# A two-layer graph network on one core: the loops of all engines with four groups per turn in place of two

## The chip, the cores and the metric

One core of a Trainium2 chip. The metric is device time in microseconds (us) of one execution; lower is better. Each engine (PE, DVE, ACT, POOL, SP) runs its own stream of instructions, and the streams meet at semaphores.

## The reference, cut to what matters

N = 6250 nodes with 128 features, E = 100000 edges sorted by `dst`.

```python
# layer 0: relational, R = 32 relations over B = 8 bases
W_rel = einsum('rb,bdf->rdf', w_comp, weight)
agg   = segment_sum(x[src] * norm, etype * N + dst)      # (R, N, 128)
h     = relu(einsum('rnd,rdf->nf', agg, W_rel) + h_bias + x @ loop_weight)
x     = layernorm(x + h)
# layer 1: an MLP on the edges, two batch norms over all edges, mean by dst
e = (x[dst] - x[src]) @ theta.T + x[src] @ phi.T
e = relu(bn(e, g0, b0))
e = relu(bn(e @ fc1.T, g1, b1))
agg = segment_sum(e, dst) / max(count(dst), 1)
x   = layernorm(x + relu(agg + x))
```

## The kernel before, in words

The kernel is written for each engine by hand, with semaphores taken and given (`take`, L53, waits for a count and takes it back). The edges are cut into NG = 49 groups of 2048: 4 chunks (k = 0 to 3) of 4 tiles of 128 edges. The nodes are cut into NBU = 13 units of 512. The passes follow one another:

- **messages** (about 75 to 1005 us): POOL gathers the rows of `x` by `src`, one DMA instruction for each tile (L563), in code that is written out for all 49 groups and isn't a loop of the program. PE multiplies, ACT and DVE scale, and `add_messages` adds into the accumulator `ACC`.
- **nodes** (about 1020 to 1130 us): `residual0`, the statistics of the layer norm, and `split_a` with `node_tables`, which write the tables `atab` and `btab` that the edges read.
- **edge features** (about 1132 to 2109 us): POOL gathers rows of `btab` (L581, written out as well), SP loads windows of `atab` (`load_windows`), PE forms the edge features in `edge_features`, and ACT writes them to DRAM (`spill`).
- **second product** (about 2131 to 2315 us): SP loads a group of `spill` of 1 MB into one of two stage buffers (`load_e`, L520), ACT applies the first batch norm and its relu (`relu_e`, L930), PE multiplies (`second_product`), DVE takes the moments of the second batch norm. A stage buffer is given back by PE.
- **sum of edges**, or pass 3 (about 2338 to 2716 us): the same loads, relu by chunk (L941), PE multiplies again (L794, L798 in `second_again`), ACT does the second relu (L950), POOL makes one-hot rows of `dst` (`one_hots`, L598), PE sums the edges of a chunk by node window into one of two PSUM banks (L813 in `sum_edges`), and DVE adds that bank to `ACC` (`add_sums`, L1083).
- **result** (about 2716 to 2799 us): `turn_sums`, `residual1`, layer norm, `result`, `store_out`.

In `add_sums` DVE reads the chunk's window from `bounds` (L383), takes the token that its last addition is over (`added`), gives a bank back (`seg_free`, L1081), waits for the next bank (`seg_ready`) and adds. PE may not begin L813 of a chunk before it has a `seg_free`; one is given ahead of the loop. DVE therefore gives the bank for a chunk while PE is one chunk ahead of it. Behind the addition each engine compares the chunk's reach with a bound and skips code for further windows (`further_windows`, L415 and L416), which these inputs don't need in pass 3; that code stands in the loop all the same.

All loops over the groups and over the node units go through one helper, `by_pairs` (L354 to L361): the bodies of the first two items and that of the last are written out, and a loop of the program (`Fori`, L358) runs over the pairs between. Two bodies per turn, since the buffers alternate: `h` and `s` are the parity of the item, `use` is the number of earlier uses of its buffer. With 49 groups a loop makes 23 turns and so jumps back 22 times; with 13 units it makes 5 turns and jumps back 4 times. The callers:

- SP: `store_tables` L482, `load_windows` L509, `load_e` L524 (twice), `store_out` L540
- POOL: `keep` L573, `one_hots` L600
- PE: `add_messages`, `turn_sums` (twice), `node_tables`, `edge_features`, `second_product`, `sum_edges`
- ACT: `copy_z`, `copy_sums`, `copy_b`, `store_e`, `relu_e`, `relu_e2`
- DVE: `add_messages` L1169, `residual0` L1227, `split_a` L1256, `edge_features` L1308, `second_moments` L1343, `sum_edges` L1375, `residual1` L1391, `result` L1398

Two of the passes exist in a wide and a narrow form (`by_width`, L395): `If(w >= 1)` at L397 and `If(w < 1)` at L399. These inputs take the narrow form, so the engine jumps forward over the whole wide loop between its compare at L397 and its compare at L399. In the built program these jumps pass over 658 and 479 instructions on DVE, 1174 and 1100 on PE, 343 on SP (a matmul of f32 counted as four, of bf16 as two).

Of the kernel before, what the change touches and what calls it, by code (L numbers as in the profile page):

```python
# [73 lines left out]
def gnn_kernel(nc, x, src, dst, etype, norm, weight, w_comp, loop_w, h_bias,  # L74
# [4 lines left out]
    NW = (N + TNODES - 1) // TNODES  # L79
# [3 lines left out]
    NBU = (NW + WPB - 1) // WPB  # L83
    NWP = NBU * WPB
    NG = (E + GROUP - 1) // GROUP
# [7 lines left out]
    LASTC = E - (NCH - 1) * CHUNK  # L93
    ZW = B * TWIN
    EVEN, ODD = NG - NG // 2, NG // 2
    assert NG % 2 == 1 and NBU % 2 == 1 and NW % 2 == 1
    assert 0 < LASTC <= CHUNK and NR * TPR == NT and FULLR == NR - 1 == WHOLE + 1 and LEDGE and NW > (NBU - 1) * WPB
    assert TPC * TPR == 2 * TPG and NC == NG // 2 + 1 and NR == (NC - 1) * TPC + 2
    assert TPC * R == P and NW == NG
# [9 lines left out]
    with ctx:  # L109
# [243 lines left out]

        def by_pairs(eng, n, body):  # L354

            body(0, 0, 0)
            body(1, 1, 0)
            with eng.Fori(1, n // 2) as i:  # L358
                body(2 * i, 0, i)
                body(2 * i + 1, 1, i)  # L360
            body(n - 1, 0, n // 2)  # L361

        def first_use(use):
# [61 lines left out]
        def _(sp):  # L425
# [48 lines left out]
            def store_tables(u, s, use):  # L474
# [5 lines left out]
                sp.dma_start(atab[rows_u, :].rearrange("(w p) n -> p w n", p=P),  # L480
                             ast[:, s, :, :, :].rearrange("p w a d -> p w (a d)")).then_inc(ast_out[s], 16)
            by_pairs(sp, NBU, store_tables)  # L482
            for o in (ast_out, bst_out):
                sp.wait_ge(o[0], 16 * (NBU - NBU // 2))
# [8 lines left out]
            def load_windows(wide_chunks):  # L493
                def one(g, h, use):
                    for k in range(CPG):
                        if k == CPG // 2 and not last(g, NG):
                            load_digits(g + 1, 1 - h)
                        reach = reach_of(sp, CPG * g + k)
                        base = least_dst(sp, reach)
                        take(sp, aw_free)  # L500
                        sp.dma_start(aw[0:WIN, k, :, :].rearrange("p a d -> p (a d)"), atab[bass.ds(base, WIN), :]).then_inc(aw_in[k], 16)

                        def further(i):
                            take(sp, awx_free)
                            at_w = nc.s_assert_within(base + i * WIN, 0, N - 1, skip_runtime_bounds_check_because="no window starts past the greatest dst")
                            sp.dma_start(awx[0:WIN].rearrange("p a d -> p (a d)"), atab[bass.ds(at_w, WIN), :]).then_inc(awx_in, 16)
                        if wide_chunks:
                            further_windows(sp, reach, further)
                by_pairs(sp, NG, one)  # L509
# [11 lines left out]
            for _ in range(2):  # L521
                take(sp, st_free, 2)
                sp.sem_inc(st_free, 2)
                by_pairs(sp, NG, load_e)  # L524
# [895 lines left out]
```

## Time and profile before

| | us |
|---|---|
| median of 3 runs | 2802.09 (2799.45 to 2804.02) |
| profiled execution, its own time | 2801.35 |
| its span | 2799.4 |

| engine | busy us | share of the span |
|---|---|---|
| PE | 2142.6 | 77% |
| POOL | 1869.0 | 67% |
| DVE | 1196.9 | 43% |
| ACT | 691.9 | 25% |

The shares are means over passes with different limits, so they are read by stretches. A row of instructions gives a count, the busy time and the mean duration; the idle time in front of them stands behind the bar, with what ended it. Names that end in q (DVEq, PEq) are the sequencer of an engine: compares, register moves, jumps and semaphores, which aren't counted as busy. L56 is the line in `take` that takes the count back, right behind its wait; an idle time that ends there was one for a semaphore.

### The profile page before, as it was taken

To read this page: it belongs to the slowest core of one execution; us is meant where nothing else is said; L and a number is where in the kernel's file an instruction comes from. 1 tells how busy PE (TensorE), PEld (TensorE's weight loads), DVE (VectorE), ACT (ScalarE), POOL (GpSimd) and SP (SyncE) were. 2 spreads that over 40 slices of the span, in tenths; PEclk is the share of its full clock that TensorE was granted. 3 is DMA by queue.
4 is the path that set the end of the run, shared out by engine and by line. 5 is a ranking of instruction groups with operands and counts; after the bars stand their busy time and mean duration, and the time that the engine had idled before them with its cause. 6 is when DMAs were issued, how large, how long until landed. Compare 5 with 4: busy or idle time off the path is not lost. (4 is left out here: it accounts for less than half of the span.)

```text
span 2799.4 us, 48564 instructions
## 1 busy us (share of the span) xinstructions
PE 2142.6 (77%) x11161; PEld 1675.1 (60%) x11162; DVE 1196.9 (43%) x3288; ACT 691.9 (25%) x997; POOL 1869.0 (67%) x2429
## 2 busy tenths in 40 slices
PE   3777767677776755688888888888887997999991
PEld 3766767666676745455555545555553336999980
DVE  4544443434344446444444444444445772111116
ACT  3211111111111122111111111111113555666650
POOL 6777777777777721677777777777771006999970
PEclk9988888888888877555555555555557998999995
DMA  6222222222222203333333333333335773333321
GB/s 141 68 67 67 60 67 68 67 60 67 67 67 60 56 17 98 111 110 126 112 124 111 125 111 124 112 123 115 120 118 204 283 280 113 130 135 133 135 90 46
DMA packets 120508, 300.24 MB, mean 107 GB/s; under 512 B 34397, under 2 KB 71282, under 8 KB 101632
## 3 DMA queue, kind: packets, MB, share of 16 engines
q1 hardware_dynamic: 63216, 145.36, 15.7%
q0 software_dynamic: 50176, 102.86, 14.2%
q10 hardware_dynamic: 7056, 51.38, 4.5%
q14 instruction: 43, 0.35, 0.0%
q8 instruction: 17, 0.28, 0.0%
HBM read 235.97 MB, written 63.51 MB: 107 GB/s over the span
## 5 line engine op out<-in xcount | busy, mean ns | idle before, releaser
L563 POOL DMA_INDIRECT G<-in_x,srcT x784 | 746.0, 951 | 252.5 <-issue 180.4
L581 POOL DMA_INDIRECT G<-btab,srcT x784 | 739.7, 943 | 248.7 <-issue 179.8
L654 PE MATMUL PS<-BIG,G 128*128 128x192 f32 x1568 | 363.3, 385 | 277.2 <-PEq L56 274.0
L739 PE MATMUL PS<-ident,G 128*128 128x128 f32 x1568 | 400.1, 437 | 183.8 <-PEq L56 162.2
L654 PEld LDWEIGHTS PS<-BIG,G 128*128 128x128 f32 x1568 | 304.1, 223 | 310.0 <-issue 308.8
L739 PEld LDWEIGHTS PS<-ident,G 128*128 128x128 f32 x1568 | 348.4, 327 | 200.5 <-issue 200.1
L1278 DVE TENSOR_SCALAR ohT<-PS,node_col 80x512 bf16<-80x512 f32 x196 | 146.4, 747 | 531.1 <-DVEq L56 531.1
L598 POOL TENSOR_SCALAR BIG<-iota_w,BIG 128x80 f32<-128x80 f32 x784 | 360.7, 481 | 18.2 <-POOLq L56 14.9
L859 ACT ACTIVATE BIG<-PS 128x768 f32<-128x768 f32 x196 | 158.8, 810 | 776.3 <-ACTq L56 776.3
L908 ACT ACTIVATE BIG<-PS 128x512 f32<-128x512 f32 x196 | 117.0, 597 | 875.3 <-ACTq L56 875.3
L663 PE MATMUL PS<-BIG 128*128 128x192 f32 x1568 | 330.1, 373 | 0.0
L1101 DVE SCALAR_TENSOR_TENSOR BIG<-PS,dst0T,BIG 128x192 f32<-128x192 f32 x784 | 323.0, 414 | 9.4 <-ACTq L858 2.7
L663 PEld LDWEIGHTS PS<-BIG 128*128 128x128 f32 x1568 | 320.7, 229 | 0.0
L1110 DVE TENSOR_TENSOR ACC<-ACC,PS 128x24 f32 x784 | 134.5, 172 | 354.3 <-DVEq L56 354.2
L747 PE MATMUL PS<-ohT,BIG 80*128 80x512 bf16 x588 | 284.1, 621 | 0.0
L798 PEld LDWEIGHTS PS<-fc1sT,G 128*128 128x128 f32 x1568 | 207.5, 192 | 5.7
L798 PE MATMUL PS<-fc1sT,G 128*128 128x128 f32 x1568 | 207.7, 275 | 0.0
L813 PE MATMUL PS<-BIG 128*128 128x80 f32 x1568 | 199.7, 270 | 1.4 <-PEq L56 1.4
L1083 DVE TENSOR_TENSOR ACC<-ACC,PS 128x80 f32 x196 | 46.8, 239 | 344.2 <-DVEq L56 344.2
L778 PE MATMUL PS<-G,fc1T 128*128 128x512 f32 x392 | 175.7, 602 | 23.7 <-PEq L56 23.7
L813 PEld LDWEIGHTS PS<-BIG 128*128 128x128 f32 x1568 | 190.9, 192 | 1.8 <-issue 1.7
L941 ACT ACTIVATE G<-BIG,small 128x512 f32<-128x512 f32 x196 | 158.0, 808 | 131.4 <-DMA BIG<-spill 122.8
(169 smaller groups left out, 1764.7 us busy)
## 6 DMA issues: line engine op xcount, KB each, us to landing
BIG<-spill SPq DMA_DIRECT2D x98, 1024.0 KB, 4.8
spill<-BIG ACTq DMA_DIRECT2D x49, 1024.0 KB, 4.5
G<-in_x,srcT POOLq DMA_INDIRECT x784, 2.5
G<-btab,srcT POOLq DMA_INDIRECT x784, 2.5
typ_i<-in_edge_type SPq DMA_DIRECT2D x97, 128.0 KB
BIG<-atab SPq DMA_DIRECT2D x196, 60.0 KB, 1.9
atab<-BIG SPq DMA_DIRECT2D x13, 384.0 KB, 2.6
btab<-bst SPq DMA_DIRECT2D x13, 256.0 KB, 2.3
```

The lines of the kernel that those rows point to most:

```text
L563: nc.gpsimd.indirect_dma_start(out=G[:, g % 2, t, :], out_offset=None, in_=x, in_offset=bass.IndirectOffsetOnAxis(ap=srcT[:, TPG * g + t:T ...
L581: nc.gpsimd.indirect_dma_start(out=G[:, g % 2, t, :], out_offset=None, in_=btab[:, :], in_offset=bass.IndirectOffsetOnAxis(ap=srcT[:, TPG ...
L598: ins = nc.gpsimd.tensor_scalar(oh3[:, k, q, :], iota_w[:, 0:WIN], dst_g[:, h, t:t + 1], None, ALU.is_equal)
L654: mm = pe.matmul(PS[:, 2 * c + q // 2, (q % 2) * ZW:(q % 2 + 1) * ZW], G[:, h, TPC * k + q, :], soh[:, p, TPC * c + q, :, :].rearrange("p ...
L663: mm = pe.matmul(PS[:, 4 + p, 0:TPP * TWIN], basis[:, b, :], zs[:, p, :, b, :], start=(b == 0), stop=(b == B - 1), skip_group_check=True)
L739: pe.matmul(PS[:, 2 + k, q * TILE:(q + 1) * TILE], G[:, h, TPC * k + q, :], ident[:, :], start=(q == 0), stop=False, skip_group_check=True)
L747: mm = pe.matmul(PS[:, 2 + k, :], aw[0:WIN, k, a, :], ohT[0:WIN, k % 2, :], start=False, stop=(a == 2), skip_group_check=True)
L778: pe.matmul(PS[:, CPG * h + k, :], fc1T[:, :], hot[:, h, k * CHUNK:(k + 1) * CHUNK], start=True, stop=True).then_inc(e2_ready, 1)
L798: mm = pe.matmul(PS[:, k, q * D:(q + 1) * D], hot[:, h, t * TILE:(t + 1) * TILE], fc1sT[:, :], start=False, stop=(q == TPC - 1), skip_grou ...
L813: mm = pe.matmul(PS[:, 4 + k % 2, 0:WIN], R2[:, k, q, :], oh3[:, k, q, :], start=(q == 0), stop=(q == TPC - 1))
L859: act.activation(zs[:, p, TPC * c:TPC * (c + 1), :, :].rearrange("p (a q) k n -> p a (q k n)", a=2), PS[:, 2 * c:2 * c + 2, 0:2 * ZW], ACT ...
L1101: ins = dve.scalar_tensor_tensor(out=soh[:, p, j, :, :], in0=over(steps0, B, TWIN), scalar=dst0T[:, bass.ds(t, 1)], in1=each(coefs[:, bass ...
```

## The change

`by_pairs` writes out the bodies of the first four items in place of two, and its loop runs over four items per turn in place of two. The last item stays written out (49 and 13 both leave a remainder of 1 by 4, which is now asserted). The items keep their order, their parity and their `use` on every engine. With 49 groups a loop makes 11 turns and jumps back 10 times; with 13 units it makes 2 turns and jumps back once. The gathers of POOL don't go through `by_pairs` and are untouched.

```diff
-    assert NG % 2 == 1 and NBU % 2 == 1 and NW % 2 == 1
+    assert NG % 4 == 1 and NBU % 4 == 1 and NW % 2 == 1
...
         def by_pairs(eng, n, body):
 
-            body(0, 0, 0)
-            body(1, 1, 0)
-            with eng.Fori(1, n // 2) as i:
-                body(2 * i, 0, i)
-                body(2 * i + 1, 1, i)
+            for i in range(4):
+                body(i, i % 2, i // 2)
+            with eng.Fori(1, n // 4) as j:
+                for i in range(4):
+                    body(4 * j + i, i % 2, 2 * j + i // 2)
             body(n - 1, 0, n // 2)
```

One turn of a loop holds so many instructions, counted in the built programs with the skipped code of further windows, and a matmul of f32 as four, of bf16 as two:

| engine, loop | before | after |
|---|---|---|
| DVE `add_messages` | 216 | 429 |
| DVE `edge_features` | 85 | 167 |
| DVE `sum_edges` (pass 3) | 280 | 558 |
| DVE `residual0`, `split_a`, `residual1` | 37, 60, 49 | 71, 117, 95 |
| PE `add_messages` | 355 | 707 |
| PE `edge_features` | 305 | 607 |
| PE `sum_edges` (pass 3) | 525 | 1047 |
| any loop of ACT, SP or POOL, at most | 69 | 136 |

What the order is on SP, in the first `load_e` loop (BIG holds the stage buffers). Before:

```order
L520 DMA BIG<-spill 128x2048 x2
L358 UNCONDITIONAL_BRANCH
L520 ISA
L520 DMA BIG<-spill 128x2048
L520 ISA
L520 DMA BIG<-spill 128x2048
L358 REGISTER_ALU
L358 COMPARE_AND_BRANCH
```

With the change:

```order
L520 DMA BIG<-spill 128x2048 x4
L358 UNCONDITIONAL_BRANCH
L520 ISA
L520 DMA BIG<-spill 128x2048
L520 ISA
L520 DMA BIG<-spill 128x2048
L520 ISA
L520 DMA BIG<-spill 128x2048
L520 ISA
L520 DMA BIG<-spill 128x2048
L358 REGISTER_ALU
L358 COMPARE_AND_BRANCH
```

Nothing has moved between the transfers; one register addition and one compare with its jump now stand behind four of them in place of two.

The end of the pass-3 loop on DVE, the last body's skipped code for further windows and then the jump (ohx are one-hot rows, ACC<-ACC,PS an addition to the accumulator); the rows read the same before and with the change:

```order
L1088 TENSOR_SCALAR ohx<-iota_w,win_off,dstT 128x80
L1094 ISA
L1094 TENSOR_TENSOR ACC<-ACC,PS 128x80
L416 ISA
L416 COMPARE_AND_BRANCH
L415 UNCONDITIONAL_BRANCH
L358 REGISTER_ALU
L358 COMPARE_AND_BRANCH
```

The compare at L358 jumps back to the first row behind the loop's own `L358 UNCONDITIONAL_BRANCH`: over 280 instructions before, over 558 with the change.

## Rows read from the trace of the kernel before

**Rows 1.** Windows by pass: busy us of each engine, granted clock, DMA share, GB/s

```profile
core 0: us, PE busy (x) PEld busy (x) DVE busy (x) ACT busy (x) POOL busy (x), PEclk, DMA share, GB/s
100.00:1000.00 900.00, 646.27 (x3543) 611.47 (x3543) 376.67 (x1523) 161.57 (x269) 681.12 (x719) 0.85 0.25 64
...
1140.00:2095.00 955.00, 781.55 (x3062) 482.54 (x3061) 426.69 (x764) 114.04 (x191) 721.82 (x766) 0.51 0.38 117
...
2345.00:2715.00 370.00, 369.92 (x3202) 364.57 (x3202) 44.89 (x188) 231.44 (x374) 353.05 (x801) 1.00 0.37 131
```

**Rows 2.** Groups by line of POOL, whole span: busy, mean ns, idle before

```profile
L563 POOL DMA_INDIRECT G<-in_x,srcT x784 | 746.0, 951 | 252.5 <-issue 180.4 <-POOLq L56 71.8 <-ACTq L856 0.3
L581 POOL DMA_INDIRECT G<-btab,srcT x784 | 739.7, 943 | 248.7 <-issue 179.8 <-POOLq L56 68.6 <-ACTq L906 0.3
```

**Rows 3.** Timeline of ACT, 2250 to 2264 us: start, duration, instruction, [idle before]

```profile
2249.71 2.09 ACT L930 ACTIVATE G<-BIG,small 128x2048 f32<-128x2048 f32 x1 [0.72 <-ACTq L56]
2254.32 2.09 ACT L930 ACTIVATE G<-BIG,small 128x2048 f32<-128x2048 f32 x1 [2.52 <-ACTq L56]
2257.30 2.09 ACT L930 ACTIVATE G<-BIG,small 128x2048 f32<-128x2048 f32 x1 [0.88 <-ACTq L56]
```

**Rows 4.** The page, part 6: what SP loads for these passes

```profile
BIG<-spill SPq DMA_DIRECT2D x98, 1024.0 KB, 4.8
```

**Rows 5.** Instructions of line L358, 2400 to 2680 us: duration ns min/median/max, starts

```profile
L358 PEldq COMPARE_BRANCH  x18: 207/208/208, 2400.2 to 2667.3; - x18
L358 DVEq COMPARE_BRANCH  x18: 56/56/56, 2401.8 to 2668.9; - x18
```

**Rows 6.** Timeline of weight loads, 2508.5 to 2514 us

```profile
2509.89 0.97 PEld L813 LDWEIGHTS PS<-BIG 128*128 128x128 f32 x8
...
2513.82 0.30 PEld L813 LDWEIGHTS PS<-BIG 128*128 128x128 f32 x2
```

**Rows 7.** Line L1081 on DVE, in 2508 to 2509 and in 2512.6 to 2513.3 us

```profile
L1081 DVEq EVENT_SEMAPHORE  x1: 21/21/21, 2508.7 to 2508.7; - x1
...
L1081 DVEq EVENT_SEMAPHORE  x1: 21/21/21, 2513.0 to 2513.0; - x1
```

**Rows 8.** DMA queues, 2352 to 2384 us (first two) and 2384 to 2700 us (last)

```profile
q8 instruction: 2, 0.03, 0.4%
q14 instruction: 2, 0.02, 0.1%
...
q1 hardware_dynamic: 5760, 41.95, 37.8%
```

**Rows 9.** Lines L397 and L399, the two compares around the wide forms

```profile
L397 PEldq COMPARE_BRANCH  x2: 3438/5438/7438, 42.5 to 1133.4; - x2
L397 DVEq COMPARE_BRANCH  x2: 63/70/76, 48.9 to 1134.2; - x2
L397 SPq COMPARE_BRANCH  x1: 50/50/50, 1132.3 to 1132.3; - x1
...
L399 DVEq COMPARE_BRANCH  x2: 50/50/50, 53.1 to 1137.2; - x2
L399 SPq COMPARE_BRANCH  x1: 40/40/40, 1135.0 to 1135.0; - x1
```

**Rows 10.** Timeline of DVE, 1029 to 1037 us (`residual0`)

```profile
1029.88 0.69 DVE L1224 SCALAR_TENSOR_TENSOR X<-PS,X 128x512 f32 x1 [0.43 <-DVEq L56]
...
1031.99 0.69 DVE L1224 SCALAR_TENSOR_TENSOR X<-PS,X 128x512 f32 x1
...
1034.43 0.69 DVE L1224 SCALAR_TENSOR_TENSOR X<-PS,X 128x512 f32 x1 [0.42 <-PE PS L705]
```

**Rows 11.** Timeline of DVE, 2741 to 2751 us (`residual1`)

```profile
2743.49 1.13 DVE L1384 SCALAR_TENSOR_TENSOR resid<-PS,rcnt,X 128x128 f32<-128x128 f32 x4 [0.40 <-DVEq L56]
...
2746.65 1.12 DVE L1384 SCALAR_TENSOR_TENSOR resid<-PS,rcnt,X 128x128 f32<-128x128 f32 x4
...
2750.37 0.87 DVE L1384 SCALAR_TENSOR_TENSOR resid<-PS,rcnt,X 128x128 f32<-128x128 f32 x3 [0.40 <-DVEq L56]
```

## The prediction, made before the changed kernel ran

> **What bounds the kernel now.** The change moves no work between engines: it takes jumps away and makes loop bodies twice as long. So I went through the passes and asked of each which wait ends last and whether a jump stands on it.
>
> In the windows by pass [rows 1] neither of the two long edge passes has a full engine: messages have PE busy 646 of 900 us, edge features 782 of 955. The groups by line of POOL [rows 2] say why: it issues 784 gathers at 951 ns and 784 at 943 ns, each with 0.32 us of idle in front (252.5/784), mostly its own "issue". 16 x (0.95 + 0.32) = 20.3 us per group, times 49 = 990 us: about the length of either pass. Those gathers are written out and have no loop. Other engines have slack there: PE 3.6 us of a group of 20.3 in edge features (20.3 x (1 - 782/955) = 3.7), more in messages.
>
> In the second product, the timeline of ACT [rows 3] shows relus of 2.09 us; the same stage buffer's next one starts 2257.30 - 2249.71 = 7.59 us later. The load takes 4.8 us [rows 4]; 4.8 + 2.09 = 6.9, and the last 0.7 are hand-offs through PE and SP. A buffer's load, its relu and its return follow one another, and the engines wait for them.
>
> The sum of edges is different: PE is busy 369.92 of 370.00 us [rows 1]. The compares of line L358 [rows 5] lie (2668.9 - 2401.8)/17 = 15.7 us apart on DVE: one turn of two groups. PE's own compare takes 208 ns and leaves no hole in its matmuls, since it is worked off ahead of them. DVE is the engine to look at: busy 45 of 370 us, but it gives PE the PSUM bank for each chunk. It gives one at 2508.7 and, behind its jump, at 2513.0 [rows 7]; the weight loads that wait for these start at 2509.89 and 2513.82 [rows 6]. The cover is 1.2 us away from the jump and 0.8 us behind it.
>
> **Who fetches code.** The DMA queues have two of kind "instruction", q8 and q14, which I read as PE's and that of the other engines. Between 2352 and 2384 us they bring two packets each, of 0.03 and 0.02 MB in all; between 2384 and 2700 us, 20 turns, only the loads of `spill` appear [rows 8]. So once inside the loop, DVE's 280 instructions per turn and PE's 525 are run from what they have loaded, and a jump back is cheap. A jump to code that isn't there shows in the compares around the wide forms [rows 9]: DVE from 48.9 to 53.1 us (4.2) and from 1134.2 to 1137.2 (3.0), over 658 and 479 instructions; SP from 1132.3 to 1135.0 (2.7) over 343; PE 3.4 and 7.4 us in its compare, over 1174 and 1100. These are forward jumps, to code that had never run, so they price a missing target; they don't say how much behind it is kept.
>
> **The change part by part.** Turns removed: 12 for each loop over groups, 3 for each over units.
>
> - *Small loops on DVE's path.* In `residual0` the additions start 2.11 us apart inside a body and 2.44 across a jump [rows 10]: 0.33 per jump, times 3 = 1.0. In `residual1` 3.16 and 3.72 [rows 11]: 0.56 x 3 = 1.7. `split_a` has no row here; I take it by the nearer of the two, 0.3 x 3 = 0.9. Sum -3.6. The loops of tables, `keep` and `result` wait for transfers: 0.
> - *Messages and edge features.* DVE's body grows to 429 instructions and PE's to 707. POOL's 20.3 us per group covers both: 0. If every jump there missed its code, it would cost at most 7.4 us once in four groups (81 us), against 4 x 3.7 = 15 us of slack: still 0.
> - *Second product.* Bodies of at most 90 instructions. The relu waits for a load [rows 3], and turns lie beside it: 0. If a turn were on that cycle it would be worth 0.3 each: see the rivals.
> - *SP's and POOL's loops.* Loads keep their order; bodies of 15 and 94 instructions: 0.
> - *Longer written-out parts.* Code that is run once comes in sequence, as today's packets between 2352 and 2384 us with no hole in PE; 0, at most one far jump's 3 us.
> - *Sum of edges.* PE's turns are hidden, 12 fewer are worth 0. DVE's body grows from 280 to 558 instructions. No row shows a body between. From below, 280 is kept; 558 is twice that and longer than the 479 of DVE's far jump. I take it as not kept: by the time the loop's end is reached, its head has been overwritten. Then each of 10 jumps back stalls DVE as a far jump does, 3.0 us (ends: SP's 2.7, DVE's 4.2) in place of 0.3. The stall stands behind the addition of a turn's last chunk and ahead of `seg_free`; what is queued behind it is that token, for which PE waits, and `r2_free` and `oh_free`, which are four deep. The token comes 2.7 us later than today, and today's cover is 0.8, less what the semaphore takes to act, which I put at 0.3 (0 to 0.5): 0.5 (0.3 to 0.8). Exposed: 2.7 - 0.5 = 2.2 us, from 2.4 - 0.8 = 1.6 to 3.9 - 0.3 = 3.6. PE is full, so nothing makes it up: 10 x 2.2 = 22 us (16 to 36). PE's 1047 instructions I take as kept: q8's packets are larger than q14's [rows 8], which speaks for a larger store, and PE keeps 525 now.
>
> Sum against the profiled execution: 2801.35 - 3.6 + 22 = 2819.8. The median of the runs is 0.7 above that execution, so 2820 (2814 to 2835).
>
> By the rows alone, what each engine keeps is open between 280 and more on DVE, 525 and more on PE. The Trainium skill (Runtime: NRT & Kernel Launch, Instruction fetch mechanics) says that the instruction store is 32 KiB for most engines, 512 instructions, and 128 KiB for PE, 2048, filled in sequence in blocks. By that rule 558 doesn't fit and 1047 does, 280 and 525 fit, and the trace agrees with the last two [rows 8]. The same page would have the 429 of the messages fit. A second page of the Trainium skill (Advanced Engine Details and Errata, Control Flow Timing) gives a compare-and-branch about 108 ns; by it the nine turns of the small loops would be worth 1.0 us, and the sum 2.6 us higher. The rows' 0.33 and 0.56 contain the refilling of the pipeline around the jump, and I keep them.
>
> **The rivals.**
>
> - *A: everything is kept.* Then only the small loops count: 2801.35 - 3.6 + 0.7 = 2798.5. For it: no instruction packet in 20 turns at 280. Against it: DVE's body doubles, and a far jump over 343 already paid. If some code is kept and the jump back costs under 0.8 us more than today, this is the result too.
> - *B: PE's body isn't kept either.* It is 1047 instructions, close to the 1100 of a far jump, and what is shown to be kept is 525. PE's jump then costs 3.4 (to 7.4) in place of 0.2. DVE's stall runs beside it, so the longer counts: 10 x 3.2 = 32, giving 2801.35 - 3.6 + 32 + 0.7 = 2830, and by the larger price 2870. Against it: PE runs ahead of its array and could hide part.
> - *C: faster.* The jump is on the cycle of a stage buffer in the second product, where 0.7 us of 7.59 are hand-offs, as ACT and SP each jump once per pair. With the pass-3 body kept and 12 turns fewer at 0.3: 3.6 more, 2801.35 - 3.6 - 3.6 + 0.7 = 2795. It decides from a turn of 0.17 us on that cycle, where the gain passes 5.6 us. Against it: the relu's idle ends by waits for the load, and two buffers overlap.
>
> **How the numbers follow.** A measurement of this kernel tells some 0.2%, 5.6 us, from no change. Chances: forecast 0.50, A 0.28, B 0.12, C 0.10. The forecast and B lie slower by over 0.2%: 0.62. A lies within: 0.28. C is faster: 0.10. The forecast alone has 2814 to 2835. The range must take in A: from 2796, under A's 2798.5, to 2838, which holds B's lower value and leaves out C and B's tail, 0.15 or so.
>
> **What the changed profile would show.** Right: in the sum of edges, instruction packets of DVE's queue in every turn; one gap of about 3 us on DVE behind the compare of L358, 31.4 us apart or a little more; PE with a hole of about 2 us behind each, and its window busy about 94%. Messages, edge features and second product as long as before within 1 us. In `residual0` and `residual1` one jump in place of four. Wrong: no instruction packets there and PE full (A); the hole on PE ahead of DVE's jump (B); the second product shorter by 3 us or more (C). A hole on DVE of 3 us that PE doesn't follow would mean that the cover was misread.

## The result, and the profile after

The changed kernel takes 2860.27 us (median of 8 runs, 2857.99 to 2862.63) against 2800.75 us (8 runs, 2799.27 to 2804.02): ratio 1.0212, 95% interval 1.0201 to 1.0223. It is slower, as forecast, but by 59 us in place of 19, outside the range.

Where the time went, by the windows of the changed kernel (the same columns and stretches as in [rows 1]):

```profile
100.00:1000.00 900.00, 639.51 (x3533) 604.49 (x3534) 374.60 (x1517) 161.33 (x268) 681.19 (x719) 0.86 0.25 65
...
1140.00:2095.00 955.00, 776.33 (x3063) 479.86 (x3061) 428.36 (x767) 114.62 (x192) 721.82 (x766) 0.51 0.37 117
...
2345.00:2715.00 370.00, 332.35 (x2731) 324.51 (x2730) 38.20 (x160) 202.81 (x322) 301.20 (x683) 0.96 0.33 115
```

The two passes with gathers do the same work in the same time; POOL's 681 and 722 us are the same to 0.1 us. Pass 3 has holes: PE is busy 332 of 370 us, and its granted clock is no longer 1.00.

The length of pass 3 is read from DVE's additions, of the kernel before first:

```profile
L1083 DVE TENSOR_TENSOR ACC<-ACC,PS x196: 236/239/241, 2340.2 to 2722.4; 128x80 f32 x196
```

and of the changed kernel:

```profile
L1083 DVE TENSOR_TENSOR ACC<-ACC,PS x196: 236/239/242, 2340.4 to 2784.1; 128x80 f32 x196
```

382.2 and 443.7 us: 61.5 more, while the span grew by 2858.1 - 2799.4 = 58.7. Everything else together gave back 2.8 us.

Within it, the instructions of line L358 on DVE, 2400 to 2720 us of the changed kernel:

```profile
L358 DVEq COMPARE_BRANCH  x9: 56/56/56, 2401.8 to 2701.8; - x9
...
L358 DVEq FUSED_REGOPS  x9: 85/85/92, 2407.1 to 2707.0; - x9
```

The compare is the jump back, and the register operation is the first instruction behind it. The turns are (2701.8 - 2401.8)/8 = 37.5 us long, where twice the 15.7 of before [rows 5] is 31.4: 6.1 us more, times 10 jumps back = 61. The register operation at the head of the loop starts 5.2 us behind the compare. DVE's queue of instruction packets, silent in this loop before [rows 8], now is not (2384 to 2700 us):

```profile
q1 hardware_dynamic: 4896, 35.65, 32.2%
q14 instruction: 50, 0.41, 0.4%
q8 instruction: 2, 0.03, 0.0%
```

50 packets in 8.4 turns are 6 per turn, of 8 KB each. So the step "as not kept" was right. Two jumps one by one, 2500 to 2560 us:

```profile
L358 DVEq COMPARE_BRANCH  x2: 56/56/56, 2514.2 to 2551.7; - x2
L358 DVEq FUSED_REGOPS  x2: 85/85/85, 2519.4 to 2557.0; - x2
```

What PE made of the first is in the timeline of its weight loads:

```profile
2514.25 0.97 PEld L813 LDWEIGHTS PS<-BIG 128*128 128x128 f32 x8
2515.10 0.14 PEld L794 LDWEIGHTS PS<-shift,onesb 96*128 96x128 bf16 x1
2515.21 1.08 PEld L798 LDWEIGHTS PS<-fc1sT,G 128*128 128x128 f32 x8
2520.59 1.07 PEld L813 LDWEIGHTS PS<-BIG 128*128 128x128 f32 x8 [4.30 <-issue]
2521.90 0.10 PEld L794 LDWEIGHTS PS<-shift,onesb 96*128 96x128 bf16 x1 [0.23 <-issue]
2521.93 1.99 PEld L798 LDWEIGHTS PS<-fc1sT,G 128*128 128x128 f32 x8
2523.81 1.45 PEld L813 LDWEIGHTS PS<-BIG 128*128 128x128 f32 x8
2525.14 0.14 PEld L794 LDWEIGHTS PS<-shift,onesb 96*128 96x128 bf16 x1
2525.25 1.08 PEld L798 LDWEIGHTS PS<-fc1sT,G 128*128 128x128 f32 x8
```

Where nothing disturbs it, one L813 follows the other by 1.96 us. PE waits 4.3 us for the bank, and then the same eight weight loads of L798 take 1.99 us in place of 1.08. The windows (columns as in [rows 1]) have the granted clock at half of full speed there:

```profile
2521.50:2524.50 3.00, 2.95 (x14) 2.67 (x14) 0.24 (x1) 1.37 (x3) 2.18 (x5) 0.50 0.01 3
```

So behind the wait PE runs at the lower of its two clock levels (1.2 for 2.4 GHz). That makes the rest of the 6.1 us, some 1.8, before it is back.

Two surprises are in the same trace. The messages loop (429 instructions), which I had taken as kept, misses too, at a lower price; here its two jumps between 500 and 600 us:

```profile
L358 DVEq COMPARE_BRANCH  x2: 68/68/68, 511.7 to 593.7; - x2
L358 DVEq MOVE  x2: 36/36/36, 514.7 to 596.5; - x2
```

3.0 and 2.8 us, hidden behind POOL's gathers. Such a miss is what I had priced; pass 3 pays 5.2.

### The profile page after: what moved, and what is told of

Its sections match the earlier page's. It is cut to its first block and busy times, and to the rows that moved or that the text cites. A ratio compares the mean times of both kernels' runs of the same rounds, so it can differ in the third digit from the quotient of the medians.

```text
span 2858.1 us, 47765 instructions
## 1 busy us (share of the span) xinstructions
PE 2153.6 (75%) x11161; PEld 1682.8 (59%) x11162; DVE 1193.9 (42%) x3288; ACT 696.3 (24%) x997; POOL 1869.3 (65%) x2429
## 5 line engine op out<-in xcount | busy, mean ns | idle before, releaser
L663 PEld LDWEIGHTS PS<-BIG 128*128 128x128 f32 x1568 | 320.3, 228 | 0.0
L813 PE MATMUL PS<-BIG 128*128 128x80 f32 x1568 | 206.8, 276 | 42.1 <-PEq L56 42.1
L813 PEld LDWEIGHTS PS<-BIG 128*128 128x128 f32 x1568 | 197.8, 198 | 44.0 <-issue 43.8
L798 PEld LDWEIGHTS PS<-fc1sT,G 128*128 128x128 f32 x1568 | 216.8, 200 | 6.4
L798 PE MATMUL PS<-fc1sT,G 128*128 128x128 f32 x1568 | 217.0, 283 | 0.0
L778 PE MATMUL PS<-G,fc1T 128*128 128x512 f32 x392 | 177.4, 605 | 22.4 <-PEq L56 22.1
```

Source lines behind the costliest of these rows:

```text
L663: mm = pe.matmul(PS[:, 4 + p, 0:TPP * TWIN], basis[:, b, :], zs[:, p, :, b, :], start=(b == 0), stop=(b == B - 1), skip_group_check=True)
L778: pe.matmul(PS[:, CPG * h + k, :], fc1T[:, :], hot[:, h, k * CHUNK:(k + 1) * CHUNK], start=True, stop=True).then_inc(e2_ready, 1)
L798: mm = pe.matmul(PS[:, k, q * D:(q + 1) * D], hot[:, h, t * TILE:(t + 1) * TILE], fc1sT[:, :], start=False, stop=(q == TPC - 1), skip_grou ...
L813: mm = pe.matmul(PS[:, 4 + k % 2, 0:WIN], R2[:, k, q, :], oh3[:, k, q, :], start=(q == 0), stop=(q == TPC - 1))
```

## The experiments

In the edits `by_fours` is `by_pairs` of the change and `by_twos` that of before.

**1. Is it DVE's loop?** First that one part alone, then all but that part. `d_sum4`, from the kernel before:

```diff
-            by_pairs(dve, NG, sum_edges)
+            by_fours(dve, NG, sum_edges)
```

> The kernel before with DVE's loop of the edge sums alone at four groups per turn (558 instructions), every other loop at two. Theory (DVE's body is longer than what DVE keeps, and each of its 10 jumps back misses): the whole 61.5 us of the changed kernel's pass 3 are here, without the 4.6 us that the other passes gave back, so the time is some 2801 + 61 = 2862 us (2858 to 2866), with DVE gaps of 5.2 us behind the compare of the loop. Rival 1 (PE's 1047 instructions miss too, or it takes the two together): DVE alone costs less, 2801 + 22 to 2801 + 45. Rival 2 (PE's loop is the cause): no change, 2801.

Measured: 2861.58 us, ratio 1.0217 (1.0200 to 1.0234). `all4_d2`, from the changed kernel:

```diff
-            by_pairs(dve, NG, sum_edges)
+            by_twos(dve, NG, sum_edges)
```

> The changed kernel with DVE's loop of the edge sums alone back at two groups per turn (280 instructions); PE's stays at 1047, all other loops at four. Theory (DVE's body alone is the cause): pass 3 is as long as before, PE full, and the small loops' gain stays: 2801 - 3.6 = 2797 us (2795 to 2799). Rival (PE's longer body has its part): over 2803, with holes on PE that DVE's turn does not explain.

Measured: 2798.84 us, ratio 0.9991 (0.9981 to 1.0001); DVE's additions run from 2340.5 to 2722.5, 382.0 us. So one loop of one engine makes the whole loss, and PE's 1047 instructions per turn cost nothing: rival B falls. The other passes give back what they were to give, as far as can be told: 2.7 us of 3.6, with an interval from no gain to 5.3.

**2. The number of groups or the length?** `d_sum4_short` has four groups per turn, without DVE's code for further windows in this pass:

```diff
-            def add_sums(g, k, bank):
+            def add_sums(g, k, bank, more=True):
...
-                further_windows(dve, reach, further)
+                if more:
+                    further_windows(dve, reach, further)
...
-                    add_sums(g, k, 4)
+                    add_sums(g, k, 4, False)
...
-            by_pairs(dve, NG, sum_edges)
+            by_fours(dve, NG, sum_edges)
```

> The kernel before with DVE's loop of the edge sums at four groups per turn, but without DVE's code for further windows in that pass (these inputs never enter it), so the body is some 200 instructions. Theory (the length of the body counts, not the number of groups in it): pass 3 as before with jumps of 0.3 us, 2801 us (2799 to 2803). Rival (four groups per turn cost something whatever the length): towards 2862.

Measured: 2799.87 us, ratio 0.9996 (0.9986 to 1.0005). Four groups per turn are free when the code that is never entered doesn't stand in the loop, which then has 178 instructions. It isn't the number of groups.

**3. How long may it be?** `d_sum3` uses that DVE's body doesn't need the parity:

```diff
+        def by_some(eng, n, per, body):
+            for i in range(per):
+                body(i)
+            with eng.Fori(1, (n - 1) // per) as j:
+                for i in range(per):
+                    body(per * j + i)
+            body(n - 1)
...
-            by_pairs(dve, NG, sum_edges)
+            by_some(dve, NG, 3, lambda g: sum_edges(g, None, None))
```

> The kernel before with DVE's loop of the edge sums alone at three groups per turn: 419 instructions, 16 turns less the written-out one, so 15 jumps back. It asks how long a body DVE keeps. Theory A (DVE keeps 512 instructions): no instruction packets in the loop, jumps at 0.3 us, 2801 us. Theory B (it keeps less, as the 429 of the messages loop suggest, whose jump took 2.9 us in the changed kernel): jumps of 2.9 us, each exposed by 2.9 - 0.3 less 0.8 of cover and more with PE's clock: 15 x (1.8 to 3.0) = 27 to 45, so 2828 to 2846 us. Theory C (any miss costs 5.2): 15 x 6.1 = 92, so 2893 us.

Measured: 2898.83 us, ratio 1.0349 (1.0332 to 1.0366): 6.5 us for each of 15 jumps, nearest to theory C. 419 instructions miss, and the jumps take 4.6 to 5.3 us. Three groups per turn are worse than four, since they jump more often.

Then the loop of two groups was made longer by instructions in code that is never entered (`pad336`), and moved by instructions in front of it, run once (`pad280_shift` with 12 pairs, `pad336_shift` with 29 pairs and the padding):

```diff
                     dve.tensor_tensor(accx, accx, PS[:, bank + 2, 0:WIN], ALU.add).then_inc(added, 1)
+                    if not isinstance(g, int):
+                        for _ in range((60 + k) // 4 // 2):
+                            dve.sem_inc(ohx_ready, 1)
...
+            for _ in range(12):
+                dve.sem_inc(ohx_ready, 1)
+                dve.sem_inc(ohx_ready, -1)
             dve.sem_inc(r2_free, CPG)
```

> The kernel before, with 56 more instructions in the pass-3 loop body of DVE, all within the code for further windows that is never entered: 336 instructions per turn of two groups. The loop starts 2522 instructions into DVE's program, which is 19.70 blocks of 128, and ends at 22.33: it touches 4 blocks, as the 429 of the messages and the 419 of the loop of three did, where 280 touch 3. Theory (what is kept is 3 whole blocks of 128, the fourth being filled ahead): misses, 22 jumps of about 5 us, 2801 + 22 x 6.2 = 2937 us. Rival (a limit between 336 and 419 instructions, whatever the blocks): 2801.

Measured: 2981.34 us, ratio 1.0642 (1.0621 to 1.0663): it misses, at 8.2 us per jump where 6.2 were expected. The jump is only little longer (5.5 to 6.0 us), but PE waits 5.2 us for the bank and then runs at the lower clock for about twice as long as in the changed kernel (granted 0.51 from 2522.0 to 2528.5 us).

> The same 336 instructions per turn, with 58 instructions more in front of the loop, run once: it starts at 20.16 blocks of 128 and ends at 22.78, so it touches 3 blocks. Theory (whole blocks count): kept, 2801 us. Rivals: if it is the length alone that counts, the same time as pad336, whichever that is.

Measured: 2986.92 us, ratio 1.0662 (1.0641 to 1.0683). It misses as well: the theory of whole blocks fails here, as I had counted the blocks.

> The kernel before with 24 instructions more in front of the pass-3 loop of DVE, run once, nothing else: the same 280 instructions per turn from 19.89 to 22.08 blocks of 128, which touches 4 blocks by 10 instructions. Theory (whole blocks count): the loop misses at every jump, some 2801 + 22 x 6 = 2933 us from two dozen harmless instructions, if the count of the blocks is right to 10 instructions. Rival (length counts): 2801.

Measured: 2802.30 us, ratio 1.0004 (0.9993 to 1.0014): no miss, against the theory again. All three fit a limit between 280 and 336 instructions. They also fit whole blocks of 128 if these begin 22 to 32 instructions away from where I count (the expectation below has the reason for that offset). Two runs were made on which the two explanations disagree in opposite directions: `pad336_84` (42 pairs in front) and `pad280_54` (27 pairs in front, no padding).

> The kernel with 336 instructions per turn in DVE's pass-3 loop, which lost 8 us per turn at two places of the loop, with 84 instructions in front of it. The theory of whole blocks has to be moved: in the kernel before the jump over skipped code is slightly dearer (0.20 for 0.135 us) in the chunks 1 and 5 of a turn, which puts the borders of the blocks there if the loop starts 22 to 32 instructions earlier than counted. By that, 280 instructions touched 3 blocks in both places tried, and 336 touched 4 in both. With 84 in front the 336 start at 20.1 to 20.2 and end at 22.7 to 22.8: 3 blocks. Theory (a loop is kept when it touches 3 blocks of 128): kept, no packets in the loop, 2801 to 2803 us. Rival (a length between 280 and 336 is the limit): it misses again, 2980 us.

> The kernel before with its 280 instructions per turn in DVE's pass-3 loop and 54 harmless instructions in front of it: by the same offset the loop starts at 19.87 to 19.96 blocks and ends at 22.06 to 22.14, so it touches 4 blocks. Theory (whole blocks): it misses at each of 22 jumps, 2801 + 22 x (6 to 8) = 2933 to 2980 us. Rival (length): 2801 us.

Measured: `pad336_84` 2812.79 us, ratio 1.0039 (1.0025 to 1.0054); `pad280_54` 2985.40 us, ratio 1.0659 (1.0640 to 1.0679). The additions of pass 3 of `pad336_84`:

```profile
L1083 DVE TENSOR_TENSOR ACC<-ACC,PS x196: 236/239/242, 2353.7 to 2735.9; 128x80 f32 x196
```

and of `pad280_54`:

```profile
L1083 DVE TENSOR_TENSOR ACC<-ACC,PS x196: 236/239/242, 2350.5 to 2910.0; 128x80 f32 x196
```

382.2 us with 336 instructions, as the kernel before; 559.5 us with 280. The longer loop is kept and the shorter one isn't: it is the place in the code, not the length. The time that `pad336_84` loses lies ahead of pass 3: its profiled run begins the additions 13.5 us later. Of these the 84 instructions take 8.2 (from the last load of L778 to the first of L798 there are 25.6 us in place of 17.4), and 4.8 are there before L778 begins, ahead of the added instructions; those stay open. The jumps of `pad280_54`, 2500 to 2550 us:

```profile
L358 DVEq FUSED_REGOPS  x2: 85/85/85, 2504.1 to 2528.0; - x2
...
L358 DVEq COMPARE_BRANCH  x2: 56/56/56, 2522.1 to 2546.0; - x2
```

The compare at 2522.1 is followed by the loop's head at 2528.0, 5.9 us on.

Whole blocks of 128 instructions, of which a loop may touch three, account for every pass-3 loop of DVE in these runs. A packet of 8 KB is one such block by the size that the prediction takes from the Trainium skill (Runtime: NRT & Kernel Launch, Instruction fetch mechanics: 512 instructions in 32 KiB). Three runs made for other questions hold the same 280 instructions elsewhere and test it further: counted in the built programs the loop begins 149 instructions later than before in `nodes4`, 189 in `nodes_flat` and 1655 in `all4_d2`, and none of them has an instruction packet between 2400 and 2700 us. With these, 13 places are tried, 7 kept and 6 missed. They fit only if the blocks begin some 23 instructions away from the count, within the 22 to 32 from before, and of the powers of two only 128 fits at all.

That a fourth block is being filled ahead meanwhile is my reading. The number of packets speaks for it: a turn brings 5 where the loop touches four blocks (`pad336`, `pad280_54`, `d_sum3`) and 6 where 558 instructions touch five, one more than it touches each time.

**4. What does the stall cost PE?** `all4_banks4` is the changed kernel with four PSUM banks for the sums:

```diff
-                        mm = pe.matmul(PS[:, 4 + k % 2, 0:WIN], R2[:, k, q, :], oh3[:, k, q, :],
+                        mm = pe.matmul(PS[:, 4 + k, 0:WIN], R2[:, k, q, :], oh3[:, k, q, :],
...
-                            mm = pe.matmul(PS[:, 6, 0:WIN], R2[:, k, q, :], ohx[:, q, :],
+                            mm = pe.matmul(PS[:, 4, 256:256 + WIN], R2[:, k, q, :], ohx[:, q, :],
...
-                dve.tensor_tensor(acc, acc, PS[:, bank + k % 2, 0:WIN], ALU.add).then_inc(added, 1)
+                dve.tensor_tensor(acc, acc, PS[:, bank + k, 0:WIN], ALU.add).then_inc(added, 1)
...
-                    dve.tensor_tensor(accx, accx, PS[:, bank + 2, 0:WIN], ALU.add).then_inc(added, 1)
+                    dve.tensor_tensor(accx, accx, PS[:, bank, 256:256 + WIN], ALU.add).then_inc(added, 1)
...
-            dve.sem_inc(seg_free, 1)
+            dve.sem_inc(seg_free, 3)
```

> The changed kernel with four PSUM banks for the edge sums in place of two, so DVE gives a bank three chunks ahead instead of one: the cover grows by two chunks, 2 x 1.96 = 3.9 us, to some 4.7. Theory (the cost is PE's wait for the bank behind a stall of 5.2 us, plus PE's lower clock after a wait of 4 us): the stall is still there, PE waits at most 1 us for it and keeps its clock, so at most 1 us per turn is lost: 2797 to 2807 us. Rival (the stall also holds up the relu of ACT or the one-hots of POOL, by r2_free and oh_free, and these hold PE up): most of the 61 us stays, over 2830.

Measured: 2824.24 us, ratio 1.0079 (1.0062 to 1.0096). The jump still takes 5.1 to 5.6 us; of 59 us lost 23 stay, not 0 to 6. That lies between the theory's 2807 and the rival's 2830. The weight loads around one turn:

```profile
2512.06 0.97 PEld L813 LDWEIGHTS PS<-BIG 128*128 128x128 f32 x8 [0.24 <-issue]
2513.37 0.10 PEld L794 LDWEIGHTS PS<-shift,onesb 96*128 96x128 bf16 x1 [0.34 <-issue]
2513.40 1.08 PEld L798 LDWEIGHTS PS<-fc1sT,G 128*128 128x128 f32 x8
2515.84 0.97 PEld L813 LDWEIGHTS PS<-BIG 128*128 128x128 f32 x8 [1.37 <-issue]
2517.07 0.10 PEld L794 LDWEIGHTS PS<-shift,onesb 96*128 96x128 bf16 x1 [0.26 <-issue]
```

The waits are short and spread (2.2 us in the turn), and L798 stays at 1.08 us: with no long wait there is no lower clock. What stays is in part the rival of the expectation. The longest wait, 1.37 us, isn't one for the bank. The timeline of POOL has its one-hot rows held up by DVE's late `oh_free`:

```profile
2513.88 5.51 POOL L598 TENSOR_SCALAR BIG<-iota_w,BIG 128x80 f32<-128x80 f32 x12 [3.06 <-POOLq L56]
```

The first four of the twelve, one chunk's, are done at 2515.7; PE takes the token for them at 2515.8, having had that of the bank since 2514.6, and L813 follows at 2515.84. The bank falls short by 0.24 us at most, at 2512.06; the next cover, the four chunks of `oh_free`, is the one that gives out. Besides the jump, DVE loses another 1.1 to 1.3 us at the first jump over skipped code behind it, which I hadn't counted and which delays that token too.

**5. Why 5.2 us and not 2.9?** SP's line L520 of the changed kernel, 2550 to 2552 us:

```profile
L520 SPq DMA_DIRECT2D BIG<-spill x1: 332/332/332, 2550.9 to 2550.9; - x1
...
DMA to landing us min/median/max: 4.8/4.8/4.8
```

SP starts a load of 1 MB 0.8 us ahead of DVE's jump at 2551.7; it lands at 2555.7, and DVE goes on 1.3 us later, at 2557.0. The queues between the jump and 2555.1 us, and from there to 2557:

```profile
q1 hardware_dynamic: 137, 1.05, 82.8%
...
q14 instruction: 1, 0.01, 1.0%
q1 hardware_dynamic: 7, 0.00, 0.2%
```

The one packet of code starts 3.4 us behind the jump, when 137 of the load's 144 packets have started. So it is at all ten jumps of the pass: the load is issued 0.7 to 0.8 us ahead of each, and the code starts 3.3 to 3.5 us behind. `all4_little` takes the load away in the changed kernel, `before_little` in the kernel before. Both leave out all but 16 columns of each load in this pass, so what they compute is wrong and only their times count:

```diff
+            def load_little(g, h, use):
+                take(sp, st_free)
+                sp.dma_start(stage[:, h, 0:16], spill[bass.ds(g, 1), :, 0:16].rearrange("o p n -> (o p) n")).then_inc(st_in[h], 16)
-            for _ in range(2):
+            for load in (load_e, load_little):
...
-                by_pairs(sp, NG, load_e)
+                by_pairs(sp, NG, load)
```

> The changed kernel, with SP's loads in pass 3 cut from 2048 to 16 columns of each stage buffer (pass 3 so works on stale data; all its instructions and semaphores stay). Theory (the fetch of the missing code stands behind a running load of 1 MB on the DMA engines): the jump back takes 2.7 to 3.0 us as in the messages pass, and by the prediction's sum 2.2 us of each are exposed: pass 3 is 22 us (16 to 30) longer than before_little's, in place of 61. Rival (the price is set by the loop's length or place in the code, not by the loads): jumps of 5.2 us, and 61 us stay.

> The kernel before with the same cut of the loads in pass 3: PE sets that pass and is full, so no change in it, 2801 us, a few us less at its start and its turns at most. Rival (the loads cost PE something): over 1% faster.

Measured: 2829.1 us (two runs, ratio 1.0100, 1.0070 to 1.0129) and 2801.9 us (1.0000, 0.9989 to 1.0012). The jumps of `all4_little`, 2500 to 2560 us:

```profile
L358 DVEq COMPARE_BRANCH  x2: 56/56/56, 2504.5 to 2538.7; - x2
L358 DVEq FUSED_REGOPS  x2: 85/85/85, 2507.4 to 2541.5; - x2
```

2.8 to 2.9 us, the price in the messages pass; the code's packet now starts 1.0 us behind the jump. And its weight loads at the first of them:

```profile
2508.50 0.97 PEld L816 LDWEIGHTS PS<-BIG 128*128 128x128 f32 x8 [1.89 <-issue]
2509.80 0.10 PEld L797 LDWEIGHTS PS<-shift,onesb 96*128 96x128 bf16 x1 [0.34 <-issue]
2509.84 1.07 PEld L801 LDWEIGHTS PS<-fc1sT,G 128*128 128x128 f32 x8
```

PE waits 1.9 us and keeps its clock (granted 1.00 from 2509 to 2515 us). The pass is 409.8 us long, 27.6 more than in `before_little`: 2.8 per jump, where the prediction's sum has 2.2. So the load makes a miss of 2.9 us into one of 5.2, and that makes a wait of PE of 1.9 us into one of 4.3 with the lower clock behind it.

**6. The small loops.** `nodes4` has the loops over 13 units at four, the others at two (`by_pairs(..., NBU, ...)` becomes `by_fours(..., NBU, ...)` in eleven places); `nodes_flat` writes them out:

```diff
         def by_pairs(eng, n, body):
 
+            if n == NBU:
+                for i in range(n):
+                    body(i, i % 2, i // 2)
+                return
```

> The kernel before with the loops over the 13 node units at four per turn on all engines, the loops over the 49 groups at two: 3 jumps back fewer in each. The prediction's first term alone: 1.0 + 0.9 + 1.7 = 3.6 us less, 2797.8 us. In the trace of the whole change those three passes are 1.8 + (split_a within the stretch of 1.9 less) + 2.0 shorter. Rival (nothing of it reaches the end): 2801.

> The kernel before with the loops over the 13 node units written out on all engines: 4 jumps back and the entry and exit of each loop less. By the same prices 4 x 0.33 + 4 x 0.3 + 4 x 0.56 = 4.8 us less: 2796.5 us; DVE's longer code in sequence costs nothing if it is fetched ahead. If the fetches of longer code show, 2801 or more.

Measured: `nodes4` 2797.27 us, ratio 0.9989 (0.9980 to 0.9998); `nodes_flat` 2786.73 us, ratio 0.9949 (0.9935 to 0.9963), the fastest of all. The first came out as worked out, the second gained three times its expectation. The timeline of `residual0` in `nodes_flat` says why:

```profile
1023.22 0.67 DVE L1228 SCALAR_TENSOR_TENSOR X<-PS,X 128x512 f32<-128x512 f32 x1
1024.92 0.67 DVE L1228 SCALAR_TENSOR_TENSOR X<-PS,X 128x512 f32<-128x512 f32 x1
```

and in the changed kernel, where the first four are written out and the others in the loop:

```profile
1024.32 0.67 DVE L1224 SCALAR_TENSOR_TENSOR X<-PS,X 128x512 f32<-128x512 f32 x1
1026.02 0.67 DVE L1224 SCALAR_TENSOR_TENSOR X<-PS,X 128x512 f32<-128x512 f32 x1
...
1031.52 0.69 DVE L1224 SCALAR_TENSOR_TENSOR X<-PS,X 128x512 f32 x1
1033.62 0.69 DVE L1224 SCALAR_TENSOR_TENSOR X<-PS,X 128x512 f32 x1
...
1035.72 0.69 DVE L1224 SCALAR_TENSOR_TENSOR X<-PS,X 128x512 f32 x1
...
1038.28 0.69 DVE L1224 SCALAR_TENSOR_TENSOR X<-PS,X 128x512 f32 x1 [0.53 <-DVEq L56]
```

A unit takes 1.70 us written out and 2.10 inside a turn of the loop, and 2.56 where a jump lies between (1035.72 to 1038.28). In the loop DVE's sequencer computes an address by register operations of 40 to 100 ns ahead of most instructions; written out, the addresses are constants and those are gone, 0.4 us of each unit. Over the ten units that stood in the loop that is 4 us, against 1.3 for its four jumps: the jump is the smaller part of this loop's price.

## Why the prediction was right in sign and wrong in size

- **What bounds each pass**: right (20.3 x 49 is 995 and not 990, and nothing hangs on it). Messages, edge features and the second product kept their length; PE in pass 3 was the place.
- **The small loops, -3.6 us**: the total was about right (`nodes4` -3.7, the rest of the changed kernel -2.8), the parts weren't. `residual0` is 1.8 us shorter where 1.0 was forecast, since two more of its bodies are written out, and the stretch with `split_a`, from the last addition of `residual0` to the first gather of `btab`, moved by 0.2 of the 0.9 us in the changed kernel, by 0.8 in `nodes4`.
- **DVE's 558 instructions aren't kept, PE's 1047 are**: both right, the second shown by `all4_d2`. The reason was too coarse. "From below, 280 is kept" is true only for the place where the loop lies; `pad280_54` shows 280 that aren't. By the Trainium skill (Runtime: NRT & Kernel Launch, Instruction fetch mechanics) the instruction store of most engines holds 512 instructions, and 429 would fit; here 429, 419, 336 and even 280 missed, and the measurement decides. Three blocks touched and one filled ahead would again make 512, which is a reading.
- **Messages: 0**: right, but not because its body was kept. It misses by 2.9 us once in four groups, and the slack covers it, as the bound in the text had it.
- **"each of 10 jumps back stalls DVE as a far jump does, 3.0 us"**: this term failed. It is 5.2 us, beyond the upper end of 4.2. This jump stands 0.8 us behind the start of a 1 MB load, in every turn; with that load gone the price is 2.8 (`all4_little`). The far jumps that I took the price from [rows 9] already differed in the traffic around them, and I had not looked: the DMA of the kernel before around the jump of 4.2 us (47 to 54 us) and the one of 3.0 us (1133 to 1138 us) was

```profile
DMA packets 933, 1.88 MB, mean 269 GB/s; under 512 B 178, under 2 KB 281, under 8 KB 930
...
DMA packets 231, 0.40 MB, mean 80 GB/s; under 512 B 80, under 2 KB 160, under 8 KB 224
```

Of these two jumps the dearer stands in the denser traffic; two are too few for a rule, but with the 2.8 and 5.2 us of `all4_little` and the changed kernel they point the same way.

- **Exposed: 2.2 us of each**: mis-sized as well. At the forecast price of the jump it is 2.8 (`all4_little`). The sum had left out that the first jump over skipped code behind it costs DVE some 1.1 us more. At 5.2 us it is 6.1: the wait of 4.3 us lowers PE's clock. A cost linear in the stall was the wrong form. Together the two terms make 10 x 6.1 = 61 us where the prediction had 10 x 2.2 = 22.
- **Rivals**: A falls by the packets in the loop, B by `all4_d2`, C by the second product (L778 takes 184.8 us before and after).

## What to carry to other kernels

A loop's body on DVE must stay short, skipped code included, and its place counts: 54 harmless instructions ahead of a loop of 280 cost this kernel 184 us, so an edit elsewhere can lose 6%. Look for instruction packets inside a loop's window; take code that is hardly ever entered out of the loop before unrolling. Price a code miss by the DMA traffic at the jump, and a wait of TensorE by what its clock does afterwards. Short loops on an engine's critical path are better written out than doubled.

## What the runs showed of the hardware that I had not expected

- The fetch behind a jump to missing code waits for bulk DMA: 2.8 us with DMA 1% busy; 5.2 us where a 1 MB load of 4.8 us was issued just before, with the code's packet starting only when 137 of its 144 packets had; 5.9 us in `pad280_54`.
- Whether DVE keeps a loop goes by the blocks of 128 instructions that it touches: 336 in three blocks ran free, 280 in four missed at each of 22 jumps.
- PE kept 1047 instructions per turn (`all4_d2`).
- After a wait of 4.3 us TensorE ran at 1.2 GHz (granted clock 0.50, eight weight loads 1.99 us for 1.08); after waits of 1.9 us it stayed at 2.4.
- The same DVE body takes 1.70 us with constant addresses and 2.10 with computed ones.
